# Two-layer graph network: the vector engine reads harmonics and column numbers from the PSUM bank of the sums

## Chip, cores and metric

The kernel runs on one core of a Trainium2 chip. The metric is the device time of one execution in microseconds; the lower, the better. The engines are named as the profile names them: PE (TensorE), DVE (VectorE), ACT (ScalarE), POOL (GpSimd) and SP (SyncE).

## The reference

There are 6,250 nodes with 160 features each (64 scalars, and 32 vectors of 3 components), and 206,250 edges sorted by their destination. Two layers follow one another. In each, every edge takes the mapped features of its source node, multiplies them by weights that a small two-step network (fc1, an activation, fc2) makes from the edge's attributes and by the edge's four harmonics, and the products are summed per destination node. A node step follows: a linear map of the sums, the residual, and a layer norm. All is float32. Of one layer:

```python
h = silu(edge_scalars @ Wfc1 * s1)          # layer 1: relu
w = h @ Wfc2 * s2                           # E x 192: w0 64, w1 64, w2 32, w3 32
e0, e1 = f0[edge_src], f1[edge_src]         # gathered rows: 64 scalars, 32 vectors
sh0, sh1 = sh[:, :1], sh[:, 1:4]            # the four harmonics of an edge
mid0 = w0 * e0 * sh0
mid1 = w3 * einsum('eum,em->eu', e1, sh1) / sqrt(3)
mid2 = w1[:, :, None] * e0[:, :, None] * sh1[:, None, :]
mid3 = w2[:, :, None] * e1 * sh0[:, :, None]
sums = segment_sum(mid, edge_dst)           # layer 0 divides by the count
x = layernorm(x + ...)                      # after a linear map of the sums
```

## The kernel before

The edges are cut into 403 chunks of 512 (4 tiles of 128 edges, an edge to a partition). Each layer goes over its chunks in one software pipeline. Its steps are written out for the first 48 chunks, then run as a loop of 16 chunks per round (`over_steps`), then are written out again. The engines are tied by semaphores alone. For chunk g:

- POOL (`gather`, L593) fetches the source rows, one indirect DMA for each tile, so four for a chunk, into one of four slots of `rows`. In one chunk of 16 (FAR_AT) only three are POOL's; the rows of the fourth tile come one by one over the SP and ACT queues. Before the gathers of chunk g it waits for the products of chunk g-4. The indices are read from `src` in SBUF. A layer has 403 x 4 - 25 = 1,587 gathers.
- PE (`fc1`, L1243; `fc2`, L1256 and L1260) makes the edge weights in PSUM banks 2 to 5; ACT (L667) applies the activation between the two.
- DVE makes in `windows` (L915) a one-hot tile `hot[..., SPH, :]` of 24 columns: the column numbers `iota` compared with each edge's place in the window `dst_rel`. It then does that step's part of the node work, which comes once in 8 chunks and is spread over the steps (in layer 0 in steps 0, 1, 4, 5, 6 and 7 of 8; in layer 1 in steps 0, 1 and 7). Then `spreads` waits for the gathered rows and for the harmonics and runs `sh_times` (L900, rows by harmonics), `spread_hot` (L894, one-hot by harmonics) and `sh_sum` (L905, a reduction). `products` (L937, L941, L945, each twice) multiplies the weights in PSUM by the rows.
- PE (`sum_edges`, L1278 and L1280, in layer 0 L1284 too) multiplies products by one-hots and so sums the edges of a window of 24 nodes into bank 6 or 7 (`win_ps[h]`, h the parity of g). Three steps later `add_sums` on DVE (L957 to L965) adds the window into `acc`.
- The node work: DVE L983 to L1021, PE L1299 to L1320, ACT L679 to L716.

The order of one step on DVE is written out:

```python
if in_range(c - 3, C):
    add_sums(l, c - 3, k - 3)
if in_range(c, C):
    windows(l, c, k)
...                                 # the node work of this step
if in_range(c, C):
    spreads(l, c, k)
    products(l, c, k, 0)
    products(l, c, k, 1)
```

`windows` of chunk g waits until the sums of chunk g-2 are in the bank of the same parity. The harmonics `sph` are loaded by SP for 8 chunks at a time, into two buffers.

Of the kernel before, what the change touches and what calls it, by code (L numbers as in the profile page):

```python
# [22 lines left out]
P = 128  # L23
MUL0, MUL1, VEC = 64, 32, 3
# [4 lines left out]
TILES = 4  # L29
# [3 lines left out]
WIN = 24  # L33
SPH = 4
AB_COLS = SPH * WIN
COUNT_COLS = AB_COLS + 2 * WIN
BLOCKS = 4
BANK = 512
QUAD = 4 * P
# [2 lines left out]
BODY = 8  # L42
# [11 lines left out]
def build(nc, d, n_nodes, n_chunks, n_ntiles):  # L54

    f32, i32 = mybir.dt.float32, mybir.dt.int32
    ALU, ACT = mybir.AluOpType, mybir.ActivationFunctionType
# [6 lines left out]
    n_quads = -(-NT // 4)  # L64
# [35 lines left out]
    with ExitStack() as ctx:  # L100
# [3 lines left out]
        def sem(name):  # L104
            return ctx.enter_context(nc.semaphore(name))
# [16 lines left out]
        iota = sb("iota", [P, WIN])  # L122
# [12 lines left out]
        sph = sb("sph", [P, 2, BODY, TILES, SPH])  # L135
# [4 lines left out]
        hot = sb("hot", [P, 2, TILES, SPH + 1, WIN])  # L140
# [21 lines left out]

        bank = [ctx.enter_context(nc.psum_tensor(f"bank{b}", [P, BANK], f32)) for b in range(8)]
        hid_ps, w_ps, win_ps = bank[0], bank[2:6], bank[6:8]
        node_ps = [bank[1], bank[0]]

        nodew_zeroed, nodew_in, nodew_ready = sem("nodew_zeroed"), sem("nodew_in"), sem("nodew_ready")
# [8 lines left out]
        table_mm, pair_dve, pair_act = sem("table_mm"), sem("pair_dve"), sem("pair_act")  # L176
# [3 lines left out]
        sph_in = [sem(f"sph_in{k}") for k in range(2)]  # L180
# [4 lines left out]
        fc1_done, hidden_ready = sem("fc1_done"), sem("hidden_ready")  # L185
        w_ready, prod_done = sem("w_ready"), sem("prod_done")
        hot_made, hot_ready = sem("hot_made"), sem("hot_ready")
        vec_made, dot_made = sem("vec_made"), sem("dot_made")
        summed, acc_added = sem("summed"), sem("acc_added")
        counted, outside_ready = sem("counted"), sem("outside_ready")  # L190
        total_done = sem("total_done")
# [18 lines left out]
        gen_hot, gen_summed, gen_added, gen_step = sem("gen_hot"), sem("gen_summed"), sem("gen_added"), sem("gen_step")  # L210
# [9 lines left out]
        def reached(n, least):  # L220

            return not isinstance(n, int) or n >= least
# [4 lines left out]
        def chunk_no(l, c):  # L227
            return l * C + c

        def ring(l, k):  # L230

            return (l * C + k) % RING

        def half(l, k):
            return (l * C + k) % 2
# [17 lines left out]
        def group_buf(l, k):  # L253
            return (l * n_groups + k // BODY) % 2

        def group_loads(l, c, k):
            return (c - k % BODY) + (8 * l * n_groups + 16 - 8 * group_buf(l, k))
# [23 lines left out]
        def held(eng, value):  # L281

            return value if isinstance(value, int) else eng.snap(value)
# [95 lines left out]
        def pairs_by(engine, q):  # L379

            return sum(1 for qq, j in pairs if qq <= q and j == engine)
# [415 lines left out]
        def _(dve):  # L797
            steps = [0]

            def own(ins):  # L800

                steps[0] += 1
                ins.then_inc(prep_step, 1)
                dve.wait_ge(prep_step, steps[0])
# [23 lines left out]
            def table_pairs(n):  # L828

                for _ in range(min(n, len(mine))):  # L830
                    p, q = mine.pop(0)
                    n_t = pair_tiles(q, 0)
                    dve.wait_ge(table_mm, 4 * q + n_t)
                    if q >= RING:
                        dve.wait_ge(table0_stored[q % RING], 16 * (q // RING))
                    for i in range(n_t):
                        done = nc.vector.tensor_tensor(
                            rows[:, q % RING, i, :], bank[(2 * p + i) % 8][:, 0:FEAT],
                            node_a[:, 4 * q + i:4 * q + i + 1].broadcast_to([P, FEAT]), ALU.mult)
                    done.then_inc(pair_dve, 1)  # L840
# [22 lines left out]
            for l in range(2):  # L863
# [3 lines left out]
                for m in (1, 2):  # L867
# [4 lines left out]
            nc.vector.tensor_scalar(convw[0][96:128, 0, ALPHA:ALPHA + 1], convw[0][96:128, 0, ALPHA:ALPHA + 1],  # L872
                                    third, None, ALU.mult).then_inc(weights_ready, 1)
            table_pairs(len(mine))

            def count_outside():

# [11 lines left out]
                nc.vector.tensor_scalar(n_outside[:, :], bank[1][0:1, 0:1], -1.0, float(n_slots),  # L889
                                        ALU.mult, ALU.add).then_inc(outside_ready, 1)  # L890

            def spread_hot(h, b, i):

                return nc.vector.tensor_tensor(  # L894
                    hot[:, h, :, 0:SPH, :],
                    hot[:, h, :, SPH:SPH + 1, :].broadcast_to([P, TILES, SPH, WIN]),
                    sph[:, b, i, :, :].unsqueeze(3).broadcast_to([P, TILES, SPH, WIN]), ALU.mult)

            def sh_times(h, slot, b, i):
                return nc.vector.tensor_tensor(  # L900
                    sh_vec[:, h, :, :, :], rows[:, slot, :, MUL0:FEAT].rearrange("p t (m u) -> p t m u", m=VEC),
                    sph[:, b, i, :, 1:SPH].unsqueeze(3).broadcast_to([P, TILES, VEC, MUL1]), ALU.mult)

            def sh_sum(h):
                return nc.vector.tensor_reduce(sh_dot[:, h, :, :],  # L905
# [3 lines left out]
            def windows(l, c, k):  # L909

                g, h, at = chunk_no(l, c), half(l, k), held(dve, c * TILES)
                if reached(g, 2):
                    dve.wait_ge(summed, g - 1)
                    dve.sem_inc(turn["dve"])
                nc.vector.tensor_tensor(  # L915
                    hot[:, h, :, SPH, :], iota[:, :].unsqueeze(1).broadcast_to([P, TILES, WIN]),
                    dst_rel[:, bass.ds(at, TILES)].unsqueeze(2).broadcast_to([P, TILES, WIN]),
                    ALU.is_equal).then_inc(hot_made, 1)

            def spreads(l, c, k):  # L920
                g, h, slot, b, i = chunk_no(l, c), half(l, k), ring(l, k), group_buf(l, k), k % BODY
                dve.wait_ge(rows_in[slot], rows_landed(l, c, k))
                if k == FAR_AT:
                    dve.wait_ge(far_copied, (c - FAR_AT) + (16 * n_far * l + 16))
                dve.wait_ge(sph_in[b], group_loads(l, c, k))
                sh_times(h, slot, b, i).then_inc(vec_made, 1)
                dve.wait_ge(hot_made, g + 1)
                spread_hot(h, b, i).then_inc(hot_ready, 1)
                dve.wait_ge(vec_made, g + 1)
                sh_sum(h).then_inc(dot_made, 1)  # L930

# [23 lines left out]
            def add_window(l, h, nodes):  # L955
                ps = win_ps[h]
                nc.vector.tensor_tensor(acc[0:MUL0, 0, nodes], acc[0:MUL0, 0, nodes], ps[0:MUL0, 0:WIN], ALU.add)  # L957
                if l == 0:
# [6 lines left out]
                return nc.vector.tensor_tensor(acc[D_AT - C_AT:P, VEC, nodes], acc[D_AT - C_AT:P, VEC, nodes],  # L965
                                               ps[D_AT - C_AT:P, AB_COLS + WIN:COUNT_COLS], ALU.add)

# [156 lines left out]
            with dve.If(outside > 0):  # L1124
# [3 lines left out]
                for l in range(2):  # L1128
                    dve.wait_ge(gen_zeroed, l + 1)

                    def general(c, g):
                        tiles = bass.ds(held(dve, c * TILES), TILES)
                        steps_before = held(dve, g * (4 + 2 * n_windows))
                        dve.wait_ge(gen_loaded, 48 * (g + 1))
                        dve.wait_ge(gen_rows, 16 * TILES * (g + 1))
                        sh_times(0, 0, 0, 0).then_inc(gen_step, 1)
                        dve.wait_ge(gen_step, steps_before + 1)
                        sh_sum(0).then_inc(gen_step, 1)
                        nc.vector.tensor_copy(gen_iota[:, :], iota[:, :]).then_inc(gen_step, 1)
                        nc.vector.tensor_copy(gen_dst[:, :], dst_i[:, tiles]).then_inc(gen_step, 1)  # L1140
                        dve.wait_ge(gen_w, g + 1)
                        dve.wait_ge(gen_step, steps_before + 4)
                        multiply(0, 0, 0)
                        multiply(0, 0, 1).then_inc(gen_prod, 1)

                        def window(v, number):

                            nodes = bass.ds(held(dve, v * WIN), WIN)
                            before = held(dve, steps_before + (v * 2 + 4))
                            nc.vector.tensor_tensor(  # L1150
                                hot[:, 0, :, SPH, :], gen_iota[:, :].unsqueeze(1).broadcast_to([P, TILES, WIN]),
                                gen_dst[:, :].unsqueeze(2).broadcast_to([P, TILES, WIN]),
                                ALU.is_equal).then_inc(gen_step, 1)
                            dve.wait_ge(gen_step, before + 1)
                            nc.vector.tensor_scalar(gen_iota[:, :], gen_iota[:, :], float(WIN), None,
                                                    ALU.add).then_inc(gen_step, 1)
                            spread_hot(0, 0, 0).then_inc(gen_hot, 1)
                            dve.wait_ge(gen_step, before + 2)
                            dve.wait_ge(gen_summed, number + 1)
                            dve.sem_inc(turn["dve"])  # L1160
                            add_window(l, 0, nodes).then_inc(gen_added, 1)
                            dve.wait_ge(gen_added, number + 1)
                            dve.sem_inc(turn["dve"])
                        over_windows(dve, g, window)
                        dve.sem_inc(gen_chunk)
                    over_general(dve, l, general)
# [300 lines left out]
```

## Time and profile before

| | us |
|---|---|
| median of 3 runs | 4126.93 |
| lowest and highest | 4125.57, 4129.03 |
| profiled execution, own time | 4123.75 |
| its span, first to last instruction | 4121.9 |
| busy: PE, DVE, POOL | 3649.5, 3405.3, 3089.9 |
| granted TensorE clock, mean | 0.952 |

The time is the span and 1.85 us around it. A group row of the profile gives line, engine, operation, tiles and shapes, count, then busy us and mean ns of one, then the idle time of the engine before them with what ended it. A timeline row gives start and duration in us. The time that POOL spends between two gathers to issue the next isn't counted as busy.

### The profile page before, as it was taken

The numbers are of one execution on the slowest core, as the hardware profiler recorded it, in microseconds if no ns is written. First come the engines' busy times: TensorE is split into PE (matmuls) and PEld (weight loads), VectorE is DVE, ScalarE is ACT, GpSimd is POOL, SyncE is SP. The second block draws the span as 40 slices with busy tenths as digits, with TensorE's granted clock in tenths as the row PEclk, the third lists the DMA queues.
The fourth block names the chain that finished last, engine by engine and source line by source line (L and its number), as shares of the span: only waits on it lengthen the run. The fifth ranks groups of instructions, "written<-read, shape, count | busy, mean of one in ns | idle before, by whom it ended". The sixth has DMA issues, their size and how long they took to land. (4 is left out here: it accounts for less than half of the span.)

```text
span 4121.9 us, 111971 instructions
## 1 busy us (share of the span) xinstructions
PE 3649.5 (89%) x24044; PEld 2970.8 (72%) x24044; DVE 3405.3 (83%) x12542; ACT 670.2 (16%) x1322; POOL 3089.9 (75%) x3198
## 2 busy tenths in 40 slices
PE   8889999898999899898978988888888888889888
PEld 6677777776777777677757777777777777777777
DVE  5788888888888888888877888888888888888887
ACT  1011211111121211112111111111111111111111
POOL 6777777777777777777757777777777777777776
PEclk9999999999999999999989999999999999999998
DMA  5333333333333333333323333333333333333332
GB/s 140 79 86 85 84 85 84 86 83 86 85 84 85 83 87 84 85 85 84 87 61 76 79 78 78 78 78 78 77 78 78 77 78 78 78 77 79 78 79 67
DMA packets 468562, 337.49 MB, mean 82 GB/s; under 512 B 286775, under 2 KB 410838, under 8 KB 468098
## 3 DMA queue, kind: packets, MB, share of 16 engines
q0 software_dynamic: 152880, 260.40, 24.6%
q1 hardware_dynamic: 309058, 70.22, 8.5%
q10 hardware_dynamic: 6160, 2.79, 0.3%
q14 instruction: 429, 3.51, 0.3%
q8 instruction: 35, 0.57, 0.1%
HBM read 312.96 MB, written 16.06 MB: 80 GB/s over the span
## 5 line engine op out<-in xcount | busy, mean ns | idle before, releaser
L593 POOL DMA_INDIRECT rows<-table,src x3174 | 3059.1, 964 | 1012.7 <-issue 883.8
L1278 PE MATMUL bank<-hot,prod 128*128 128x96 f32 x6448 | 1406.1, 301 | 394.8 <-DVE acc L965 360.3
L1278 PEld LDWEIGHTS bank<-hot,prod 128*128 128x128 f32 x6448 | 1022.4, 197 | 601.5 <-DVE prod L945 319.8
L1280 PE MATMUL bank<-hot,prod 128*128 128x48 f32 x6448 | 1148.8, 261 | 0.0
L1280 PEld LDWEIGHTS bank<-hot,prod 128*128 128x128 f32 x6448 | 1013.8, 198 | 0.0
L667 ACT ACTIVATE hidden<-bank 128x256 f32<-128x256 f32 (+1 forms) x806 | 395.0, 490 | 3016.9 <-PE bank L1243 2977.4
L1243 PE MATMUL bank<-attr,fc1w 128*128 128x256 f32 (+1 forms) x1612 | 761.1, 556 | 2.9 <-ACT hidden L667 2.5
L937 DVE TENSOR_TENSOR prod<-bank,rows 128x256 f32<-128x256 f32 x1612 | 676.7, 420 | 104.4 <-PE bank L1260 3.2
L1260 PEld LDWEIGHTS bank<-fc2w,hidden 100*128 100x128 f32 x3224 | 573.6, 198 | 219.8 <-issue 203.1
L900 DVE TENSOR_TENSOR sh_vec<-rows,sph 128x384 f32<-128x384 f32 x806 | 449.7, 558 | 314.1 <-DMA rows<-table,src 307.0
L1256 PE MATMUL bank<-fc2w,hidden 128*128 128x384 f32 x1612 | 626.4, 514 | 0.0
L1260 PE MATMUL bank<-fc2w,hidden 100*128 100x192 f32 x3224 | 613.3, 335 | 0.0
L941 DVE TENSOR_TENSOR prod<-bank,rows 128x192 f32<-128x192 f32 x1612 | 560.8, 348 | 0.0
L905 DVE TENSOR_REDUCE sh_dot<-sh_vec 128x128 f32<-128x384 f32 x806 | 472.5, 586 | 0.0
L894 DVE TENSOR_TENSOR hot<-hot,sph 128x384 f32<-128x384 f32 x806 | 444.5, 551 | 0.0
L1256 PEld LDWEIGHTS bank<-fc2w,hidden 128*128 128x128 f32 x1612 | 328.4, 204 | 144.6 <-issue 18.6
L945 DVE TENSOR_TENSOR prod<-bank,sh_dot 128x64 f32<-128x64 f32 x1612 | 346.5, 215 | 0.0
L1243 PEld LDWEIGHTS bank<-attr,fc1w 128*128 128x128 f32 (+1 forms) x1612 | 236.6, 188 | 28.0 <-ACT hidden L667 4.5
L915 DVE TENSOR_TENSOR hot<-iota,dst_rel 128x96 f32<-128x96 f32 x806 | 208.5, 259 | 53.5 <-PE bank L1284 23.4
L957 DVE TENSOR_TENSOR acc<-acc,bank 64x24 f32 x806 | 130.4, 162 | 121.4 <-issue 115.5
L963 DVE TENSOR_TENSOR acc<-acc,bank 64x72 f32 x806 | 187.7, 233 | 11.0
L965 DVE TENSOR_TENSOR acc<-acc,bank 32x24 f32 x806 | 149.8, 186 | 11.9
(109 smaller groups left out, 1560.8 us busy)
## 6 DMA issues: line engine op xcount, KB each, us to landing
far<-table SPq DMA_DIRECT2D x4000, 0.6 KB
rows<-table,src POOLq DMA_INDIRECT x3174
far<-table ACTq DMA_DIRECT2D x2400, 0.6 KB
attr<-in_attr SPq DMA_DIRECT2D x201, 64.0 KB
attr<-in_attr SPq DMA_DIRECT2D x201, 40.0 KB
sph<-in_sph SPq DMA_DIRECT2D x100, 64.0 KB
x_in_t<-in_xt SPq DMA_DIRECT2D x49, 96.0 KB
rows<-far SPq DMA_DIRECT2D x50, 80.0 KB
```

The costliest lines, as they stand in the source:

```text
L593: return nc.gpsimd.indirect_dma_start(out=rows[:, slot, t, :], out_offset=None, in_=d[f"table{l}"][0:NT * P, :], in_offset=bass.IndirectOf ...
L667: return nc.scalar.activation(hidden[0:n, h, 0:COLS[l]], hid_ps[0:n, 0:COLS[l]], h_func[l], scale=h_scale[l])
L894: return nc.vector.tensor_tensor(hot[:, h, :, 0:SPH, :], hot[:, h, :, SPH:SPH + 1, :].broadcast_to([P, TILES, SPH, WIN]), sph[:, b, i, :, ...
L900: return nc.vector.tensor_tensor(sh_vec[:, h, :, :, :], rows[:, slot, :, MUL0:FEAT].rearrange("p t (m u) -> p t m u", m=VEC), sph[:, b, i, ...
L905: return nc.vector.tensor_reduce(sh_dot[:, h, :, :], sh_vec[:, h, :, :, :].rearrange("p t m u -> p t u m"), AX.X, ALU.add)
L937: nc.vector.tensor_tensor(out[:, :, 0:C_AT].rearrange("p t (s u) -> p t s u", s=2), w[:, :, 0:2 * MUL0].rearrange("p t (s u) -> p t s u", ...
L941: nc.vector.tensor_tensor(out[:, :, C_AT:D_AT].rearrange("p t (m u) -> p t m u", m=VEC), w[:, :, C_AT:C_AT + MUL1].unsqueeze(2).broadcast_ ...
L1243: return mm(hid_ps[0:n, 0:COLS[l]], fc1w[l][:, :], attr[:, b, i, 0:COLS[l]], start=True, stop=True)
L1256: return mm(ps[:, 0:2 * WNUM], hidden[:, h, q * P:(q + 1) * P], fc2w[0][:, :, :].rearrange("p b n -> p (b n)"), start=True, stop=True)
L1260: last = mm(ps[:, t * WNUM:(t + 1) * WNUM], hidden[0:H[1], h, e:e + P], fc2w[1][:, 0, :], start=True, stop=True)
L1278: mm(ps[:, 0:AB_COLS], p[:, 0:C_AT], o[:, 0:SPH, :].rearrange("p b w -> p (b w)"), start=(t == 0), stop=last, skip_group_check=True)
L1280: done = mm(ps[:, AB_COLS:COUNT_COLS], p[:, C_AT:PROD], o[:, 0:SPH + 1:SPH, :], start=False, stop=last, skip_group_check=True)
```

## The change

Banks 6 and 7 have 512 columns. The sums use 168 of them. The change puts two things behind them in both banks: the 16 harmonics of the chunk's four tiles per edge, and the 24 column numbers. The column numbers are copied once, ahead of the layers. The harmonics of each chunk are copied from SBUF by a new DVE `tensor_copy` in `windows`, right behind the comparison; the wait for their load moves there from `spreads`, which now waits for the copy. L915, L900 and L894 read these operands from PSUM. The path for unsorted edges (not run with these inputs) keeps its SBUF operands.

```diff
 COUNT_COLS = AB_COLS + 2 * WIN
+SPH_AT = COUNT_COLS + WIN
+IOTA_AT = SPH_AT + TILES * SPH
...
+        sph_ps = [ps[:, SPH_AT:IOTA_AT].rearrange("p (t m) -> p t m", t=TILES) for ps in win_ps]
+        iota_ps = [ps[:, IOTA_AT:IOTA_AT + WIN] for ps in win_ps]
...
             table_pairs(len(mine))
+            dve.wait_ge(pair_act, pairs_by(1, n_quads))
+            for h in range(2):
+                own(nc.vector.tensor_copy(iota_ps[h], iota[:, :]))
...
-            def spread_hot(h, b, i):
+            def spread_hot(h, harmonics):
                 return nc.vector.tensor_tensor(
                     hot[:, h, :, 0:SPH, :],
                     hot[:, h, :, SPH:SPH + 1, :].broadcast_to([P, TILES, SPH, WIN]),
-                    sph[:, b, i, :, :].unsqueeze(3).broadcast_to([P, TILES, SPH, WIN]), ALU.mult)
+                    harmonics.unsqueeze(3).broadcast_to([P, TILES, SPH, WIN]), ALU.mult)
...
-            def sh_times(h, slot, b, i):
+            def sh_times(h, slot, harmonics):
                 return nc.vector.tensor_tensor(
                     sh_vec[:, h, :, :, :], rows[:, slot, :, MUL0:FEAT].rearrange("p t (m u) -> p t m u", m=VEC),
-                    sph[:, b, i, :, 1:SPH].unsqueeze(3).broadcast_to([P, TILES, VEC, MUL1]), ALU.mult)
+                    harmonics[:, :, 1:SPH].unsqueeze(3).broadcast_to([P, TILES, VEC, MUL1]), ALU.mult)
...
                 nc.vector.tensor_tensor(
-                    hot[:, h, :, SPH, :], iota[:, :].unsqueeze(1).broadcast_to([P, TILES, WIN]),
+                    hot[:, h, :, SPH, :], iota_ps[h].unsqueeze(1).broadcast_to([P, TILES, WIN]),
                     dst_rel[:, bass.ds(at, TILES)].unsqueeze(2).broadcast_to([P, TILES, WIN]),
                     ALU.is_equal).then_inc(hot_made, 1)
+                dve.wait_ge(sph_in[b], group_loads(l, c, k))
+                nc.vector.tensor_copy(sph_ps[h], sph[:, b, k % BODY, :, :]).then_inc(sph_copied, 1)
...
-                dve.wait_ge(sph_in[b], group_loads(l, c, k))
-                sh_times(h, slot, b, i).then_inc(vec_made, 1)
+                dve.wait_ge(sph_copied, g + 1)
+                sh_times(h, slot, sph_ps[h]).then_inc(vec_made, 1)
                 dve.wait_ge(hot_made, g + 1)
-                spread_hot(h, b, i).then_inc(hot_ready, 1)
+                spread_hot(h, sph_ps[h]).then_inc(hot_ready, 1)
```

## Rows read from the trace of the kernel before

**Rows 1.** The waits of POOL: engine, line, releaser: us in total, times, longest.

```profile
POOL rows L593 <- issue: 883.8, 2899, 0.3
POOL rows L593 <- DVE prod L945: 81.9, 269, 0.3
POOL rows L593 <- DMA table<-maps: 26.3, 1, 26.3
POOL rows L593 <- DMA table<-rows: 19.5, 1, 19.5
```

**Rows 2.** The line of the gathers: count, min/median/max ns, first and last start in us.

```profile
L593 POOL DMA_INDIRECT rows<-table,src x3174: 942/946/1411, 50.9 to 4102.4; - x199
```

**Rows 3.** Groups of POOL: whole span, then 130 to 2060, then 2110 to 4100 us.

```profile
L593 POOL DMA_INDIRECT rows<-table,src x3174 | 3059.1, 964 | 1012.7 <-issue 883.8 <-DVE prod L945 81.9 <-DMA table<-maps 26.3
...
L593 POOL DMA_INDIRECT rows<-table,src x1517 | 1469.4, 969 | 462.3 <-issue 419.1 <-DVE prod L945 42.9 <-DMA src<-in_src 0.3
...
L593 POOL DMA_INDIRECT rows<-table,src x1576 | 1511.5, 959 | 480.5 <-issue 441.2 <-DVE prod L945 38.4 <-DMA src<-in_src 0.9
```

**Rows 4.** Timeline, layer 0 from 1352.6 us: start, duration, engine.

```profile
1352.62 0.55 DVE L900 TENSOR_TENSOR sh_vec<-rows,sph 128x384 f32<-128x384 f32 x1
1353.09 0.55 DVE L894 TENSOR_TENSOR hot<-hot,sph 128x384 f32<-128x384 f32 x1
1353.15 1.31 POOL L593 DMA_INDIRECT rows<-table,src  x1 [0.30 <-issue]
...
1354.62 0.35 DVE L941 TENSOR_TENSOR prod<-bank,rows 128x192 f32<-128x192 f32 x1
1354.76 0.95 POOL L593 DMA_INDIRECT rows<-table,src  x1 [0.30 <-issue]
```

**Rows 5.** Timeline, layer 0 from 1005.2 us.

```profile
1005.26 0.55 DVE L894 TENSOR_TENSOR hot<-hot,sph 128x384 f32<-128x384 f32 x1
...
1005.73 0.59 DVE L905 TENSOR_REDUCE sh_dot<-sh_vec 128x128 f32<-128x384 f32 x1
...
1005.98 0.95 POOL L593 DMA_INDIRECT rows<-table,src  x1 [0.30 <-issue]
...
1006.45 0.42 DVE L937 TENSOR_TENSOR prod<-bank,rows 128x256 f32<-128x256 f32 x1
...
1009.21 0.16 DVE L994 TENSOR_TENSOR small<-small,node_a 128x1 f32<-128x1 f32 x1
...
1009.41 0.28 DVE L998 TENSOR_SCALAR small<-bank,small 128x1 f32<-128x1 f32 x1
```

**Rows 6.** Groups of DVE by line, whole span: busy us, mean ns, idle before.

```profile
L937 DVE TENSOR_TENSOR prod<-bank,rows 128x256 f32<-128x256 f32 x1612 | 676.7, 420 | 104.4 <-PE bank L1260 3.2 <-PE bank L1256 0.4 <-DVE sh_dot L905 0.4
...
L900 DVE TENSOR_TENSOR sh_vec<-rows,sph 128x384 f32<-128x384 f32 x806 | 449.7, 558 | 314.1 <-DMA rows<-table,src 307.0 <-issue 0.2
...
L945 DVE TENSOR_TENSOR prod<-bank,sh_dot 128x64 f32<-128x64 f32 x1612 | 346.5, 215 | 0.0
...
L868 DVE COPY convyz<-convw 64x32 f32<-64x32 f32 x4 | 0.5, 177 | 0.1
...
L871 DVE COPY convyz<-ident 64x1 f32<-64x1 f32 x1 | 0.1, 134 | 0.0
```

**Rows 7.** Groups of DVE in 400 to 2000 us (layer 0): L900, L915 and L957.

```profile
L900 DVE TENSOR_TENSOR sh_vec<-rows,sph 128x384 f32<-128x384 f32 x319 | 178.0, 558 | 62.9 <-DMA rows<-table,src 60.3
...
L915 DVE TENSOR_TENSOR hot<-iota,dst_rel 128x96 f32<-128x96 f32 x319 | 82.4, 258 | 30.4 <-PE bank L1284 20.7 <-issue 0.2
...
L957 DVE TENSOR_TENSOR acc<-acc,bank 64x24 f32 x319 | 51.4, 161 | 54.7 <-issue 54.2
```

**Rows 8.** Groups of DVE in 2400 to 4000 us (layer 1): L900.

```profile
L900 DVE TENSOR_TENSOR sh_vec<-rows,sph 128x384 f32<-128x384 f32 x321 | 179.1, 558 | 136.8 <-DMA rows<-table,src 133.4 <-issue 0.2
```

**Rows 9.** Busy us of each engine in the same two stretches, clock and DMA behind.

```profile
400.00:2000.00 1600.00, 1449.38 (x10291) 1148.36 (x10290) 1373.15 (x5224) 307.68 (x638) 1217.31 (x1256) 0.96 0.35 85
2400.00:4000.00 1600.00, 1412.22 (x8683) 1182.97 (x8681) 1316.34 (x4703) 224.27 (x402) 1214.02 (x1267) 0.96 0.32 78
```

More of the change, by code:

```diff
@@ L187, in build @@
         hot_made, hot_ready = sem("hot_made"), sem("hot_ready")
-        vec_made, dot_made = sem("vec_made"), sem("dot_made")
+        vec_made, dot_made, sph_copied = sem("vec_made"), sem("dot_made"), sem("sph_copied")
         summed, acc_added = sem("summed"), sem("acc_added")
@@ L911, in windows @@
                 g, h, at = chunk_no(l, c), half(l, k), held(dve, c * TILES)
+                b = group_buf(l, k)
                 if reached(g, 2):
@@ L915, in windows @@
                 nc.vector.tensor_tensor(
-                    hot[:, h, :, SPH, :], iota[:, :].unsqueeze(1).broadcast_to([P, TILES, WIN]),
+                    hot[:, h, :, SPH, :], iota_ps[h].unsqueeze(1).broadcast_to([P, TILES, WIN]),
                     dst_rel[:, bass.ds(at, TILES)].unsqueeze(2).broadcast_to([P, TILES, WIN]),
                     ALU.is_equal).then_inc(hot_made, 1)
+                dve.wait_ge(sph_in[b], group_loads(l, c, k))
+                nc.vector.tensor_copy(sph_ps[h], sph[:, b, k % BODY, :, :]).then_inc(sph_copied, 1)
             def spreads(l, c, k):
-                g, h, slot, b, i = chunk_no(l, c), half(l, k), ring(l, k), group_buf(l, k), k % BODY
+                g, h, slot = chunk_no(l, c), half(l, k), ring(l, k)
                 dve.wait_ge(rows_in[slot], rows_landed(l, c, k))
@@ L1135, in general @@
                         dve.wait_ge(gen_rows, 16 * TILES * (g + 1))
-                        sh_times(0, 0, 0, 0).then_inc(gen_step, 1)
+                        sh_times(0, 0, sph[:, 0, 0, :, :]).then_inc(gen_step, 1)
                         dve.wait_ge(gen_step, steps_before + 1)
@@ L1156, in window @@
                                                     ALU.add).then_inc(gen_step, 1)
-                            spread_hot(0, 0, 0).then_inc(gen_hot, 1)
+                            spread_hot(0, sph[:, 0, 0, :, :]).then_inc(gen_hot, 1)
                             dve.wait_ge(gen_step, before + 2)
```

## Prediction, made before the changed kernel ran

> **What bounds the kernel now.** I began with the busy shares: PE 89%, DVE 83%, POOL 75%. By them PE sets the pace. They mislead, since the time in which POOL issues a DMA isn't counted as busy. The waits of POOL show it [rows 1]: nothing but the one wait between the layers (26.3 us) is longer than 0.3 us, and 0.3 us is also what a gather takes to be issued when nothing is waited for. The waits put down to the products of DVE have the same 0.3 us, so DVE never holds POOL up. POOL thus runs gathers back to back from 50.9 us to the end of the last one at 4102.4 + 0.95 us, and 18.6 us of tail follow in the span of 4121.9 us. A gather costs its 946 ns [rows 2] and 0.305 us of issue (1012.7 less the 26.3 and the first wait of 19.5 us on the table, over 3,173 [rows 1, 3]). Check: 50.9 + 3174 x 1.251 + 26 + 18.6 = 4066 us. That is 56 us short of the span, and the page says where they are: the gathers' mean is 964 ns where the median is 946 [rows 2, 3]. 3059.1 - 3174 x 0.946 = 56.5 us is the time by which some gathers are stretched, up to 1,411 ns. The stretch is 23 ns a gather in layer 0 and 13 ns in layer 1 [rows 3], so 1587 x 0.023 = 36 us and 1587 x 0.013 = 21 us.
>
> What stretches them shows in the timeline. At 1353.15 a gather starts 0.06 us after L894 did, which has both inputs in SBUF, and lasts 1.31 us. L894 ends at 1353.64; the gather gets longer by 0.36 us, the 0.49 us until then less 0.13 us. The next one, beside L941 (one input in PSUM), lasts 0.95 [rows 4]. So does the one that starts in the midst of L905, as long an instruction with a single SBUF input [rows 5]. 
>
> The Trainium skill (SBUF — State Buffer, Who interferes with whom) has the lock: a DVE instruction with two SBUF inputs contends with a GpSimd instruction that reads SBUF, one with at most one SBUF input doesn't. By that rule, the trace agrees. But the same section infers that a `tensor_tensor` leaves the descriptors of a DMA alone, since these need the write interface; by that the change would save nothing (rival 3), and the 1.31 us beside L894 speaks against it.
>
> **The change, part by part.** (a) L900, L894 and L915 get one input from PSUM. Then none that runs in each chunk has two SBUF inputs; L1021 (49 times) and the one-column L994 still do. POOL gets back up to 56.5 us. Bounds: from the least gather of 942 ns instead of the median it would be 69 us; at the least nothing, if the lock were by something else.
>
> (b) Does a PSUM input make these three longer? No row has just this form. The nearest are the products, which read a bank and SBUF: 420 and 215 ns at 256 and 64 columns [rows 6], a line of 1.07 ns a column on 147 ns. At 384 columns it gives 557, where L900 with two SBUF inputs takes 558; at 96 it gives 250, where L915 takes 258 [rows 7]. I take 0, at best -8 ns. The upper bound comes from L998, one column from a bank with two pointer scalars, 0.28 us, against 0.16 for L994, one column from SBUF [rows 5]: 0.12 us, of which the pointers may be the most.
>
> The Trainium skill (VectorE: DVE Perf Modes, The TRN2 errata) gives 120 cycles of fixed cost with a PSUM source against 58 with SBUF, at 0.96 GHz an estimate of 65 ns more for each of the three. The line through the products disagrees. By the page's figure the sum would be near rival 2.
>
> (c) The new copy of 16 columns. COPY takes 134 ns at one column and 177 at 32 [rows 6], so about 155 ns (bounds 134 and 177); a PSUM output isn't in the trace. Where an independent DVE instruction follows, it starts some 0.08 us before the end of the one ahead (L900 to L894: 0.47 apart at 0.55 us [rows 4]), so the copy costs 0.07 us. Where L900 comes right behind, it must wait for the copy's end. Such a wait costs 0.04 us beyond the end for L998 behind L994, and 0.13 for L937 behind L905 [rows 5], where PE is waited for as well. I take the first: 0.155 + 0.04 = 0.19 us (bounds 0.17 and 0.31). In layer 0 6 of 8 chunks have node work between, in layer 1 3 of 8. In 400 to 2000 us (319 chunks of layer 0) that is 239 x 0.07 + 80 x 0.19 = 32 us; in 2400 to 4000 us 120 x 0.07 + 201 x 0.19 = 47 us. All of it is hidden where DVE waits for rows anyway, and what is queued behind it (the products, and so PE's sums and POOL's slots) has that slack. The wait for the harmonics moves ahead of the node work; the load is a group of 8 chunks ahead and no wait on it shows before. No DMA is added or moved.
>
> (d) Can DVE keep up with a faster POOL? In layer 0, DVE spends 60.3 us waiting for rows in these 1600 us [rows 7], so its own need is 1540, with the copies 1572 us. POOL's need without stretches is 1600 - 1256 x 0.023 = 1571 us. A tie: the copies use up what room there is. A further 20.7 us of wait for PE [rows 7] shrinks when DVE runs later, and PE is idle for 151 us of the 1600 [rows 9]. The four slots of rows buffer the rest: the stall of 3 us at the head of each round, 54.2 us in the window [rows 7], doesn't reach POOL even now. So layer 0 gets its 36 us but for 0 to 4. In layer 1 DVE needs 1600 - 133.4 + 47 = 1514 us against POOL's 1583 [rows 8, 9]: its 21 us come back whole.
>
> (e) Two copies of the column numbers with a wait each, ahead of the layers: 2 x 0.2 us beside DVE's wait for the first gathers. Nothing.
>
> The sum: 4121.9 - 56.5 = 4065.4, with 1.85 us around it 4067; plus 1 us for what the tie in layer 0 may lose, 4068 for the profiled execution. The median lies 3.2 us above the profiled time: 4071.
>
> **Rivals.** 1: DVE becomes the bound in layer 0. At the upper bounds of (c) the copies cost 239 x 0.09 + 80 x 0.31 = 46 us, DVE needs 1586, and the window gains 14 instead of 29 us, the layer 18. With layer 1's 21 the median is 4088. For it: the tie in (d). Against: the wait for PE that gives way. A bit of (b) added would bring it to some 4105.
>
> 2 (the other side): reading PSUM costs time in L900, L894 and L915. With 0.08 us each, 0.24 us a chunk, layer 0's window needs 1572 + 77 = 1649 us, 49 more than now, the layer 62 us; layer 1 needs 1514 + 77 = 1591, still 9 under, a gain of 11. The median is 4178. It decides from the point where layer 0 loses more than layer 1 gains (21 us, 17 in the window): (1617 - 1572)/319 = 0.14 us a chunk, 0.05 us for each of the three. For it only L998; against it the line through the products.
>
> 3: the lock isn't of the two inputs, and the change doesn't do what it says. The stretches stay and the copies are mostly hidden: 4127. Against: L905 and L941 beside undisturbed gathers.
>
> **How the numbers follow.** Forecast 0.70, within 4060 to 4082; rival 1 0.13, up to 4115; more than forecast (the 942 ns) 0.03; rival 3 0.05; rival 2 and whatever else slows DVE 0.09. Below 4058 and above 4100 lie about 2 in 10, so the range is 4058 to 4100. A difference of under 0.2% (8 us) can't be told from none. Faster 0.86, same 0.05, slower 0.09.
>
> **What would show it.** Right: the gathers' mean falls from 964 to 946 or 947 ns, their longest to near 1.0 us, the waits of POOL stay at 0.3 us; L900, L894 and L915 stay at 558, 550 and 258 ns; the copy takes some 155 ns; DVE's waits for rows shrink from 307 to some 150 us, in layer 0 most. Wrong: gathers of over 1.1 us beside L900 or L894 (rival 3), POOL waiting for L945 by more than 0.3 us (rival 1), L900 and L894 at over 0.6 us (rival 2).

## The result and the profile after

The changed kernel takes 4068.89 us in the median of 4 runs (4067.53 to 4070.04), the kernel before 4126.77 beside it; the ratio is 0.9856, 95% interval 0.9844 to 0.9868. That is 1.4% faster. Forecast were 4071 us and a range of 4058 to 4100. The profiled execution took 4070.04 us, its span is 4068.2 us, 53.7 less than before.

The page of the changed kernel, engine POOL: the gathers (now L599) as a group.

```profile
L599 POOL DMA_INDIRECT rows<-table,src x3174 | 3002.4, 946 | 1015.3 <-issue 874.6
```

Their line (count, min/median/max ns), and below it that of the new copy.

```profile
L599 POOL DMA_INDIRECT rows<-table,src x3174: 942/946/1419, 51.3 to 4048.4; - x199
...
L930 DVE COPY bank<-sph x806: 166/168/178, 48.1 to 4050.1; 128x16 f32<-128x16 f32 x162
```

The waits of POOL.

```profile
POOL rows L599 <- issue: 874.6, 2869, 0.4
POOL rows L599 <- DVE prod L957: 91.0, 297, 0.8
POOL rows L599 <- DMA table<-maps: 28.1, 1, 28.1
```

The mean of a gather fell from 964 to 946 ns, the median stayed [rows 2, 3]: the stretches are gone beside the instructions that run in each chunk. The longest gather still takes 1419 ns, against the near 1.0 us that was forecast: it stands beside L888, which has two SBUF inputs and runs once, between the layers.

```profile
2062.96 1.84 DVE L888 SCALAR_TENSOR_TENSOR inside<-dst_rel,inside 128x1612 f32<-128x1612 f32 x1
2064.20 1.42 POOL L599 DMA_INDIRECT rows<-table,src  x1 [28.12 <-DMA table<-maps]
```

3059.1 - 3002.4 = 56.7 us of POOL's busy time went, and the idle time before the gathers rose by 2.6 us, of which 1.8 are in the wait between the layers. With the tail, 0.3 us longer, that is the 53.7 us.

DVE over the whole span. L909 is L900 of before, L903 is L894, L925 is L915.

```profile
L909 DVE TENSOR_TENSOR sh_vec<-rows,bank 128x384 f32<-128x384 f32 x806 | 444.4, 551 | 211.2 <-DMA rows<-table,src 201.4
L903 DVE TENSOR_TENSOR hot<-hot,bank 128x384 f32<-128x384 f32 x806 | 441.0, 547 | 0.0
L925 DVE TENSOR_TENSOR hot<-bank,dst_rel 128x96 f32<-128x96 f32 x806 | 207.7, 258 | 45.7 <-PE bank L1296 19.4 <-issue 1.3
```

A PSUM input made none of them longer: L909 takes 551 ns after 558, L925 258 after 258 [rows 6, 7], and L903 547 after 551. In 400 to 2000 us, layer 0:

```profile
L909 DVE TENSOR_TENSOR sh_vec<-rows,bank 128x384 f32<-128x384 f32 x325 | 178.6, 550 | 4.7 <-DMA rows<-table,src 1.0
L925 DVE TENSOR_TENSOR hot<-bank,dst_rel 128x96 f32<-128x96 f32 x325 | 83.8, 258 | 22.5 <-PE bank L1296 11.3 <-issue 1.1
...
L969 DVE TENSOR_TENSOR acc<-acc,bank 64x24 f32 x325 | 52.9, 163 | 78.3 <-issue 77.9
```

DVE waited 60.3 us for rows here, now 1.0 [rows 7]. All room of DVE in layer 0 is used up. One thing wasn't priced: the stall at the head of a round (the issue time before L969) rose from 54.2 to 77.9 us. In layer 1 (2400 to 4000 us) room is left; the wait was 133.4 us [rows 8]:

```profile
L909 DVE TENSOR_TENSOR sh_vec<-rows,bank 128x384 f32<-128x384 f32 x325 | 179.6, 553 | 117.1 <-DMA rows<-table,src 113.3
```

### The profile page after: what moved, and what is told of

It reads as the page before. It is cut to its first block and busy times, and to the rows that moved or that the text cites. A ratio compares the mean times of both kernels' runs of the same rounds, so it can differ in the third digit from the quotient of the medians.

```text
span 4068.2 us, 112208 instructions
## 1 busy us (share of the span) xinstructions
PE 3626.8 (89%) x24044; PEld 2979.9 (73%) x24044; DVE 3442.8 (85%) x13350; ACT 670.4 (16%) x1322; POOL 3033.3 (75%) x3198
## 5 line engine op out<-in xcount | busy, mean ns | idle before, releaser
L599 POOL DMA_INDIRECT rows<-table,src x3174 | 3002.4, 946 | 1015.3 <-issue 874.6
L1290 PE MATMUL bank<-hot,prod 128*128 128x96 f32 x6448 | 1408.4, 301 | 361.4 <-DVE acc L977 340.1
L1290 PEld LDWEIGHTS bank<-hot,prod 128*128 128x128 f32 x6448 | 1034.5, 198 | 544.1 <-DVE prod L957 234.0
L909 DVE TENSOR_TENSOR sh_vec<-rows,bank 128x384 f32<-128x384 f32 x806 | 444.4, 551 | 211.2 <-DMA rows<-table,src 201.4
L1268 PE MATMUL bank<-fc2w,hidden 128*128 128x384 f32 x1612 | 614.2, 505 | 0.0
L903 DVE TENSOR_TENSOR hot<-hot,bank 128x384 f32<-128x384 f32 x806 | 441.0, 547 | 0.0
L957 DVE TENSOR_TENSOR prod<-bank,sh_dot 128x64 f32<-128x64 f32 x1612 | 346.6, 215 | 0.0
L969 DVE TENSOR_TENSOR acc<-acc,bank 64x24 f32 x806 | 130.9, 162 | 145.7 <-issue 141.2
L925 DVE TENSOR_TENSOR hot<-bank,dst_rel 128x96 f32<-128x96 f32 x806 | 207.7, 258 | 45.7 <-PE bank L1296 19.4
L977 DVE TENSOR_TENSOR acc<-acc,bank 32x24 f32 x806 | 149.8, 186 | 11.7
```

What stands on the lines that cost most here:

```text
L599: return nc.gpsimd.indirect_dma_start(out=rows[:, slot, t, :], out_offset=None, in_=d[f"table{l}"][0:NT * P, :], in_offset=bass.IndirectOf ...
L903: return nc.vector.tensor_tensor(hot[:, h, :, 0:SPH, :], hot[:, h, :, SPH:SPH + 1, :].broadcast_to([P, TILES, SPH, WIN]), harmonics.unsque ...
L909: return nc.vector.tensor_tensor(sh_vec[:, h, :, :, :], rows[:, slot, :, MUL0:FEAT].rearrange("p t (m u) -> p t m u", m=VEC), harmonics[:, ...
L1268: return mm(ps[:, 0:2 * WNUM], hidden[:, h, q * P:(q + 1) * P], fc2w[0][:, :, :].rearrange("p b n -> p (b n)"), start=True, stop=True)
L1290: mm(ps[:, 0:AB_COLS], p[:, 0:C_AT], o[:, 0:SPH, :].rearrange("p b w -> p (b w)"), start=(t == 0), stop=last, skip_group_check=True)
```

## The experiments

Each ratio is against the kernel before, run on the same chip. The changed kernel's is 0.9856. The profiled executions are read by two numbers of one row, the busy time of POOL's gathers and its idle time before them: 3002.4 and 1015.3 us in the changed kernel. A stretch shows in the first, a POOL that must wait for DVE in the second.

**One SBUF operand given back at a time.** x1_sh_sbuf, x2_hot_sbuf, x3_iota_sbuf:

```diff
-                sh_times(h, slot, sph_ps[h]).then_inc(vec_made, 1)
+                sh_times(h, slot, sph[:, group_buf(l, k), k % BODY, :, :]).then_inc(vec_made, 1)
```
```diff
-                spread_hot(h, sph_ps[h]).then_inc(hot_ready, 1)
+                spread_hot(h, sph[:, group_buf(l, k), k % BODY, :, :]).then_inc(hot_ready, 1)
```
```diff
-                    hot[:, h, :, SPH, :], iota_ps[h].unsqueeze(1).broadcast_to([P, TILES, WIN]),
+                    hot[:, h, :, SPH, :], iota[:, :].unsqueeze(1).broadcast_to([P, TILES, WIN]),
```

> The changed kernel, with L900's harmonics read from SBUF again; copy, L894 and L915 as changed. Theory (a gather that starts beside a DVE instruction with two SBUF inputs stands until that ends): some gathers are stretched again, only beside L900, by up to 0.45 us; about a third to a half of the 57 us come back, so 4088 to 4098 us, and no gather beside L894 is longer than 0.96 us. Rival (the gain came from a shift of DVE against POOL, which the copy makes): 4069 us, gathers at 946 ns.

Measured: 4117.44 us in the median, the runs from 4105.58 to 4148.48, ratio 0.9988 (0.9966 to 1.001). The profiled execution took 4105.58 us. Its timeline in layer 0, where L909 alone has two SBUF inputs:

```profile
540.60 0.56 DVE L909 TENSOR_TENSOR sh_vec<-rows,sph 128x384 f32<-128x384 f32 x1
541.07 0.55 DVE L903 TENSOR_TENSOR hot<-hot,bank 128x384 f32<-128x384 f32 x1
541.12 0.95 POOL L599 DMA_INDIRECT rows<-table,src  x1 [0.30 <-issue]
...
819.04 0.55 DVE L909 TENSOR_TENSOR sh_vec<-rows,sph 128x384 f32<-128x384 f32 x1
819.07 1.34 POOL L599 DMA_INDIRECT rows<-table,src  x1 [0.30 <-issue]
```

This is the reading of the stretches in one picture. A gather that starts 0.03 us into L909 takes 1.34 us; one that starts 0.05 us into L903, the same instruction as in [rows 4] but with one input in PSUM, takes 0.95. The group of its gathers:

```profile
L599 POOL DMA_INDIRECT rows<-table,src x3174 | 3037.3, 957 | 1015.8 <-issue 894.2 <-DVE prod L957 70.1 <-DMA table<-maps 30.9
```

34.9 us of stretches came back and 0.5 us of idle time, of a span 35.5 us longer. Counted over all gathers of the trace, the stretches stand beside L909 and next to none beside L903. The price was forecast as a third to a half of the 57 us; it is 61%. The profiled execution is the fastest of the ten and lies 8 us above the forecast of 4088 to 4098, the median 19 us: by the median this one operand costs the whole gain, and the further 12 us aren't in this trace.

> The changed kernel, with L894's harmonics read from SBUF again; the rest as changed. Theory of the two SBUF inputs: gathers stretched beside L894 only, a half to two thirds of the 57 us, 4096 to 4108 us. Rival (shift by the copy): 4069 us.

Measured: 4110.19 us (4108.85 to 4111.48), ratio 0.9956 (0.994 to 0.9973). Beside L903 with two SBUF inputs a gather stands again:

```profile
1199.69 0.55 DVE L903 TENSOR_TENSOR hot<-hot,sph 128x384 f32<-128x384 f32 x1
1199.80 1.27 POOL L599 DMA_INDIRECT rows<-table,src  x1 [0.31 <-issue]
```
```profile
L599 POOL DMA_INDIRECT rows<-table,src x3174 | 3041.3, 958 | 1015.3 <-issue 866.2 <-DVE prod L957 98.2 <-DMA table<-maps 29.9
```

38.9 us are stretches, the span is 38.8 longer, a little above the two thirds and the 4108 us that were the upper end of the forecast. The rival of a mere shift falls with both runs by the length of their gathers: copy and waits are all there. The two parts add up to 74 us, more than the 57 that both cost together before. Counted in the same way, 21 of those 57 us stood beside L900 and 35 beside L894. So what an instruction costs isn't its own: it depends on where the gathers happen to start beside it.

> The changed kernel, with the column numbers of L915 read from SBUF again. Theory: L915 has two SBUF inputs but takes 0.26 us, so a gather that meets it loses at most 0.13 us and few do: 4069 to 4076 us, mean of the gathers 946 to 948 ns. Rival (any meeting costs the same): as many stretched gathers as beside L900, 4085 us or more.

Measured: 4122.13 us (4098.96 to 4141.9), ratio 0.9983 (0.996 to 1.0007): both theories missed. The profiled execution took 4103.81 us:

```profile
L599 POOL DMA_INDIRECT rows<-table,src x3174 | 3012.3, 949 | 1039.7 <-issue 897.7 <-DVE prod L957 86.7 <-DMA table<-maps 33.0
```

The stretches are 9.9 us, near what was forecast for L925 (949 ns against 948 at most). The rest of this execution, 24.4 us, is idle time: POOL waits for DVE. The median is 18 us above this execution, the second fastest of the ten; so the times of x1 and x3 alone don't tell a stretch from a wait, only the traces do. One such place in layer 0:

```profile
1259.86 0.17 DVE L969 TENSOR_TENSOR acc<-acc,bank 64x24 f32 x1 [3.88 <-issue]
...
1264.70 0.21 DVE L957 TENSOR_TENSOR prod<-bank,sh_dot 128x64 f32<-128x64 f32 x1
...
1265.75 0.95 POOL L599 DMA_INDIRECT rows<-table,src  x1 [2.46 <-DVE prod L957]
```

After the stall of 3.88 us at the head of a round POOL has no slack left, stands for 2.46 us and goes on 0.84 us after the products. The tie of layer 0 has tipped to DVE's side. L925 is as long as before, but other instructions start later. One of them is L1000 behind the copy:

```profile
1204.22 0.17 DVE L930 COPY bank<-sph 128x16 f32<-128x16 f32 x1
1204.42 0.16 DVE L1000 TENSOR_SCALAR small<-bank 128x1 f32<-128x1 f32 x1
```

It starts 0.20 us after the copy, where in the changed kernel it is 0.08 (the timelines under x8 show that pair). L1014 behind the copy does the same, and L909 starts 0.39 us after L1029 instead of 0.28, and 0.35 after L1033 instead of 0.23. That is 0.12 us in 4 of 8 chunks of layer 0, 201 x 0.12 = 24 us, as much as the idle time. Why they start later is told under x8.

**The copy alone.** x4_copy_only has the three edits above together: all operands in SBUF, the copy and its waits kept.

> The changed kernel, with all three instructions reading SBUF again; the copies and their waits stay. What the copies cost by themselves. Theory: the stretches are back (mean of the gathers 960 to 970 ns), POOL is the bound by itself and hides the copies: 4120 to 4135 us. Rival (the copies shift DVE out of the gathers' way, and that is the gain): 4070 us. Third (the copies are on the path): above 4140 us.

Measured: 4161.24 us (4157.85 to 4164.04), ratio 1.0081 (1.0064 to 1.0098), slower than the kernel before.

```profile
L599 POOL DMA_INDIRECT rows<-table,src x3174 | 3090.8, 974 | 1014.6 <-issue 858.7 <-DVE prod L957 105.5 <-DMA table<-maps 29.6
```

The time misses the forecast of 4120 to 4135 us and lies where the third theory had it (above 4140). But it isn't that theory, that the copies are on the path: POOL is never held up (idle 1014.6). The stretches grew, by 88.4 us against the changed kernel and 31.7 against the one before. More gathers meet a DVE instruction with two SBUF inputs (358 over 1.0 us, 277 before): the copies shift DVE into the gathers' way, the opposite of the rival's shift. The copies alone cost some 33 us, and the PSUM operands are worth some 93 beside them (1.0081 and 0.9856 of 4127); the 57 us of before are no fixed property of the instructions.

**More or less DVE work.** x5_two_copies adds a second, independent copy; x6_act_copy moves the copy to ACT, and the comparison reads the column numbers from SBUF again, as in x3_iota_sbuf.

```diff
+                nc.vector.tensor_copy(spare_ps[h], sph[:, b, k % BODY, :, :])
                 nc.vector.tensor_copy(sph_ps[h], sph[:, b, k % BODY, :, :]).then_inc(sph_copied, 1)
```

> The changed kernel with a second, independent copy of the harmonics into spare columns ahead of the first, about 0.08 us more of DVE time in each chunk of both layers. Theory (in layer 0 DVE and POOL need the same time, in layer 1 DVE has over 100 us to spare): layer 0 gets longer by up to 403 x 0.08 = 32 us, layer 1 by nothing, 4090 to 4101 us, and POOL shows waits for L957 of over 0.5 us in layer 0. Rival (POOL alone is the bound in both layers, with room): 4069 us.

Measured: 4101.13 us (4079.52 to 4115.8), ratio 0.9932 (0.9906 to 0.9959). Its group and its longest wait for DVE:

```profile
L600 POOL DMA_INDIRECT rows<-table,src x3174 | 3004.7, 947 | 1044.6 <-issue 900.4 <-DVE prod L959 92.9 <-DMA table<-maps 30.6
```
```profile
POOL rows L600 <- DVE prod L959: 92.9, 228, 2.8
```

Busy +2.3, idle +29.3 us. It fits the theory of the tie: 403 x 0.08 = 32 us more work for DVE in layer 0. But two other things moved in layer 0 (130 to 2040 us) as well: the stall at the head of a round fell from 81.8 to 57.7 us, and DVE's waits for PE rose from 21.1 to 38.2 us. They nearly cancel, and the table in the next section takes them all together.

```diff
+            def copy_harmonics(l, c, k):
+                g, h, b = chunk_no(l, c), half(l, k), group_buf(l, k)
+                if reached(g, 2):
+                    act.wait_ge(summed, g - 1)
+                    act.wait_ge(hot_ready, g - 1)
...
+                act.wait_ge(sph_in[b], group_loads(l, c, k))
+                nc.scalar.copy(sph_ps[h], sph[:, b, k % BODY, :, :]).then_inc(sph_copied, 1)
```

> The changed kernel with the copy of the harmonics made by ACT, which waits for the sums of chunk g-2; the column numbers are read from SBUF again. DVE is relieved of some 75 us in all. Theory (POOL is the bound): only the small losses of layer 0 come back, 4064 to 4070 us, and DVE's waits for rows rise from 201 to 260 us or more. Rival (DVE is the bound in layer 0 now): over 10 us faster than the changed kernel, under 4058 us. Against both: the round trip over ACT comes late in chunks without node work, slower than 4075 us.

Measured: 4147.28 us (4140.49 to 4153.4), ratio 1.0062 (1.0045 to 1.0079). The waits of PE show what was overlooked:

```profile
PE bank L1297 <- DVE acc L984: 244.4, 180, 4.4
PE bank L1262 <- ACT hidden L673: 129.9, 174, 1.8
```

The second wait is new; it was 2.5 us. ACT, in order, stands on the sums of chunk g-2 before it can apply the next activation; PE gets it late, and DVE gets PE's sums late: its waits for PE in layer 0 rose from 21.1 to 73.6 us. The idle time before the gathers is 1079.7 us, 64 more. DVE had less work and was later all the same. The stretches beside the comparison, now with two SBUF inputs, and the later starts of x3 are in this time too (mean of the gathers 948 ns), so it isn't the price of ACT's copy alone.

**The place of the code.** x7_pad32, x7_pad64 and x7_pad96 put 32, 64 and 96 one-column memsets of a spare tile ahead of the layers.

```diff
+            for e in range(32):
+                nc.vector.memset(padding[:, e:e + 1], 0.0)
```

> The changed kernel with 32 one-column memsets of a spare tile put on DVE ahead of the layers; nothing in the loops changes. DVE's stall at the head of each round of 16 chunks is 3.9 us in layer 0 of the changed kernel and 2.8 us in layer 1, where the kernel before has 2.7 and 2.8. Theory P (it depends on the place of the loop in the instruction stream): it takes another value in one layer or both, between 2.7 and 5.3 us; with 2.7 in layer 0 the time is 4065 to 4069 us, with 5 us in layer 0 it is over 4080. Theory L (it depends on the length of the loop's body): 3.9 and 2.8 us, 4069 us.

> As the run before with 64 memsets. Theory P: a third value of the stalls, the time by layer 0's: 4065 to 4069 us at 2.7 us, over 4080 at 5 us. Theory L: 3.9 and 2.8 us, 4069 us.

> As the run before with 96 memsets. Theory P: a fourth pair of stalls; the time follows that of layer 0. Theory L: 3.9 and 2.8 us, 4069 us.

Measured: 4095.25 us (ratio 0.993, 0.9907 to 0.9954), 4072.24 (0.9876, 0.986 to 0.9893) and 4068.61 (0.987, 0.9854 to 0.9887). The queue that loads instructions (packets, MB, share) in the changed kernel, then in x7_pad96:

```profile
q14 instruction: 451, 3.69, 0.3%
```
```profile
q14 instruction: 430, 3.52, 0.3%
```

And the stall in layer 0 (130 to 2040 us), changed kernel, then x7_pad96:

```profile
DVE acc L969 <- issue: 81.8, 21, 4.1
```
```profile
DVE acc L972 <- issue: 57.1, 22, 3.0
```

Theory P holds for the stall: the loop is the same, only its place moved, and the stall went from 3.9 to 2.6 us a round, with 21 packets of instructions fewer, about one a round. x7_pad32 has 451 packets too; there part of the stall (17.3 us) stands in the midst of the round, before L980. But the time doesn't follow the stall: x7_pad64 and x7_pad96 have the short one and are no faster than the changed kernel, and x7_pad32 is about 0.7% slower with a sum of stalls like the changed kernel's. x7_pad32 costs 30 us (0.993 against 0.9856); 23.9 us of them are idle time of POOL in the profiled execution. Its stalls are no longer, but DVE waits longer for PE, 38.8 us in layer 0 for the 21.1 of the changed kernel:

```profile
DVE hot L928 <- PE bank L1299: 32.6, 64, 1.5
DVE prod L952 <- PE bank L1271: 6.2, 16, 0.5
```

x7_pad64 has these longer waits too (42.2 us), and the short stalls pay for them. Why PE's sums come later is open.

**The copy first.** x8_copy_first puts the copy ahead of the comparison; x9_copy_first_pad96 has the 96 memsets besides.

```diff
+                dve.wait_ge(sph_in[b], group_loads(l, c, k))
+                nc.vector.tensor_copy(sph_ps[h], sph[:, b, k % BODY, :, :]).then_inc(sph_copied, 1)
                 nc.vector.tensor_tensor(
                     hot[:, h, :, SPH, :], iota_ps[h].unsqueeze(1).broadcast_to([P, TILES, WIN]),
...
-                dve.wait_ge(sph_in[b], group_loads(l, c, k))
-                nc.vector.tensor_copy(sph_ps[h], sph[:, b, k % BODY, :, :]).then_inc(sph_copied, 1)
```

> The changed kernel with the copy of the harmonics ahead of the comparison L925 instead of behind it, so that L925 lies between the copy and L909, which waits for it. Theory (in layer 0 DVE and PE are so full that what DVE needs decides how late it gets): a chunk without node work costs 0.08 us for the copy instead of 0.20, layer 0 keeps more of POOL's slack, and the time is 4064 to 4069 us with DVE's waits for rows over 220 us. Rival (the order is of no matter): 4069 us and 201 us of waits. Against: the copy now stands ahead of L925 in the wait for the sums, and the place of the code changes nothing.

> The same with the 96 memsets ahead of the layers, which shortened DVE's stall at the head of a round of layer 0 from 3.9 to 2.7 us. Both reliefs together give DVE some 2.6 us more room in each round of layer 0: 4064 to 4067 us, the runs within 4 us of each other. Rival: as x8_copy_first.

Measured: 4134.98 us, ratio 1.0023 (1.0014 to 1.0032), and 4087.19 us, 0.9907 (0.9892 to 0.9922). Both forecasts (4064 to 4069 and 4064 to 4067 us) missed, and so did the rival. A swap of two instructions lost all of the gain. The timelines of x8_copy_first and of the changed kernel:

```profile
1257.93 0.18 DVE L926 COPY bank<-sph 128x16 f32<-128x16 f32 x1 [0.45 <-PE bank L1296]
1258.13 0.26 DVE L927 TENSOR_TENSOR hot<-bank,dst_rel 128x96 f32<-128x96 f32 x1
1258.31 0.15 DVE L1000 TENSOR_SCALAR small<-bank 128x1 f32<-128x1 f32 x1
```
```profile
1306.16 0.26 DVE L925 TENSOR_TENSOR hot<-bank,dst_rel 128x96 f32<-128x96 f32 x1
1306.33 0.17 DVE L930 COPY bank<-sph 128x16 f32<-128x16 f32 x1
1306.41 0.15 DVE L1000 TENSOR_SCALAR small<-bank 128x1 f32<-128x1 f32 x1
```

In the changed kernel the next instruction starts 0.08 us after the copy does. In x8_copy_first the comparison starts 0.20 us after it, 0.02 past its end: it is held, with no wait on the copy in the code. The price is 0.12 us in each chunk with node work, 3 of 4 in layer 0: 302 x 0.12 = 36 us. POOL's idle time rose by 65.9; DVE's longer waits for PE in layer 0, 49.4 us after 21.1, make up the rest. In x9_copy_first_pad96 the shorter stalls give some 15 us back, and those waits are 18.5 us. In x8_copy_first POOL waits for the products:

```profile
POOL rows L599 <- DVE prod L957: 144.6, 316, 3.9
```

The Trainium skill (VectorE: DVE Perf Modes, Two Vector instructions with no wait between them) has a rule for it: an instruction waits for all earlier ones to finish when its first input from a memory, or its output into one, starts in another group of 32 partitions than the first input that was last read from that memory, or the output last written there. The comparison reads PSUM at partition 0, the last read of PSUM before it is L977's at partition 96, and the copy doesn't read PSUM. By that rule, the trace agrees; in the changed kernel L925 pays the same hold behind L977, where it was paid before too. The rule fits x3_iota_sbuf as well: there the comparison doesn't read PSUM, so the next to do so at partition 0 is held, L1000 or L1014 behind the copy or L909. L1000 and L1014 read another bank than the copy has just written, so it isn't the reading of a bank just written that holds them.

**A control.** x10_before_pad32 is the kernel before with the 32 memsets.

> The kernel before with the 32 memsets that made the changed kernel 26 us slower. Theory (the kernel before has 7.4 us or more of slack between the products and POOL, so the place of its code can't reach the end): same as the kernel before within 5 us, POOL's longest wait 0.3 us. Rival (the memsets or the place of the code cost by themselves): 10 to 30 us slower than the kernel before.

Measured: 4136.61 us (4135.0 to 4141.96), ratio 1.0028 (1.0018 to 1.0037), 12 us slower.

```profile
L594 POOL DMA_INDIRECT rows<-table,src x3174 | 3070.8, 967 | 1014.3 <-issue 877.1 <-DVE prod L948 87.5 <-DMA table<-maps 27.8
```

POOL is never held up (idle 1014.3, before 1012.7), as forecast. Yet the time isn't the same within 5 us; it falls into the rival's 10 to 30 us. It isn't the memsets' own cost either: the stretches grew by 11.7 us. 355 gathers take over 1.0 us where it was 277; they meet the same two instructions at other times. The forecast had left out that the kernel before is sensitive in this way.

## Why the prediction was right

- The bound: right. POOL runs back to back before and after, and each difference of profiled spans here is that of its busy and idle time to within 1 us.
- (a), two SBUF inputs: right in cause and size, 56.7 us for 56.5. Shown by x1 and x2: the stretches come back with the operand that is given back, and stay away from the instruction that keeps its PSUM input. So rival 3 falls. x4 shows that the copies don't help by themselves. What the stretches add up to isn't fixed: it changes with where the gathers start.
- (b), the PSUM input costs nothing: right, 551 and 258 ns. The estimate of 65 ns more for each, from the Trainium skill (VectorE: DVE Perf Modes, The TRN2 errata), isn't seen, and rival 2 falls.
- (c), the copy: right within 0.02 us. It takes 168 ns for 155, costs 0.08 us where node work follows (0.07 forecast), and L909 starts behind its end as forecast. What the forecast left out: before, L988 and L1002 read PSUM behind the comparison and started 0.29 us after it, past its end; now L1000 and L1014 start 0.25 us after it, with the copy between. In these 2 of 8 chunks the copy costs less than nothing. In layer 1 the waits for rows fell by 20 us where 1583 - 1514 = 69 us were to be left and 113 are; so of all waits for rows 201 us are left and not some 150. Part of it: where L909 waits for rows anyway, a copy takes from that wait only the 0.09 us that it adds (0.17 less 0.08 beside L925), not 0.19, some 20 us in 201 chunks. The rest is open.
- (d), the tie in layer 0: right, and closer than it was priced. DVE's waits for rows went to 1.0 us. The forecast of DVE's need was 1572 us for 319 chunks, 4.93 a chunk; measured are 1599 for 325, 4.92. This agreement is partly luck: the longer stall (+24 us in the window) wasn't foreseen, the smaller wait for PE (11.3 us for 20.7) was only named, and the 2 of 8 chunks of (c) gave some 9 us more (81 times 0.04 us less instead of 0.07 more). x5 and x3 show the tie from above. POOL lost nothing because the four slots of rows held a slack, in the timeline of before 7.4 us or more between the products of chunk g-4 and the gathers of chunk g; in the changed kernel it runs down to nothing in places, with a longest wait of 0.8 us. That is over the 0.3 us that was named as the sign of rival 1, which came no further.
- (e): right; the first gather starts at 51.3 us instead of 50.9.
- The sum: 4068 us were forecast for the profiled execution and 4070 measured. The median was put 3.2 us above it and lies 1.2 below, so of the 2 us between 4071 and 4069 nothing can be read.

Where the variants lose their time can be added up. The table has, for layer 0 (130 to 2040 us), all of DVE's idle time put down to issue (the stalls above all) and to PE; its further work, from the counts above; the sum, less that of the changed kernel; and beside it the idle time of POOL before its gathers, whole span, less the changed kernel's.

| | issue | PE | further work | sum | POOL idle |
|---|---|---|---|---|---|
| changed kernel | 84.5 | 21.1 | | 0 | 0 |
| x7_pad96 | 63.1 | 21.0 | | -21.5 | -3.1 |
| x7_pad64 | 63.5 | 42.2 | | +0.1 | +2.1 |
| x7_pad32 | 81.4 | 38.8 | | +14.6 | +23.9 |
| x9_copy_first_pad96 | 69.1 | 18.5 | 36 | +18.0 | +16.4 |
| x3_iota_sbuf | 82.6 | 26.2 | 24 | +27.2 | +24.4 |
| x5_two_copies | 66.8 | 38.2 | 32 | +31.4 | +29.3 |
| x8_copy_first | 80.1 | 49.4 | 36 | +59.9 | +65.9 |

Each us that DVE loses in layer 0 beyond the changed kernel costs POOL about one; a us that it gains gives next to nothing back. That is the tie, and it explains x3_iota_sbuf and most of x7_pad32, where 9 us stay open.

Open is what makes DVE's waits for PE differ, and with it the wide spread of the runs of x1, x3 and x5 (36 to 43 us). In all of them DVE has little wait for rows left in layer 0 and PE is over 90% busy (1460 of 1600 us in the changed kernel; before it was 1449, but with 60 us of waits for rows left), so a small delay of either is passed on. Within a kernel the granted clock goes with the time: in x1 the fastest run has a mean of 0.948 and the slowest 0.936, in x3 0.943 and 0.938, in x5 0.945 and 0.936; the changed kernel's runs have 0.951 and 0.952. Whether a lower clock makes PE late, or PE's idle time lowers the clock, no run here separates. No variant tried was faster than the changed kernel.

## What to carry to other kernels

Look at the durations of a serial engine's identical instructions: where mean and median differ, the difference times the count is what something else takes from it, and the timeline of the longest ones names it. Here that was a VectorE instruction with both inputs in SBUF beside GpSimd's gathers, and an input in PSUM ended it at no cost in its own length. When such a gain brings two engines to a tie, price what else moves by 0.1 us a step: an instruction put between two others, the order in which PSUM is read at different partitions, a copy on another in-order queue, even code that moves. Then read the waits and not only the times: x1 and x3 have nearly the same ratio (0.9988 and 0.9983) and lost the gain in different ways.

## What the runs showed of the hardware

- A stretch ends with the DVE instruction: 1.34 us for a gather that starts at the start of a 0.55 us instruction, 0.95 us beside an equal one with one input in PSUM.
- The sum of such stretches depends on the phase: 57 us before, 88 in x4_copy_only, 12 us more than before from 32 memsets ahead of the loops.
- The stall at the head of a DVE loop depends on where the loop lies in the instruction stream: 2.6 to 3.9 us in layer 0, with one more packet of instructions a round; in x5_two_copies up to 5.3 us in layer 1.
- Two DVE instructions without a wait between them aren't always overlapped. A copy and the next instruction start 0.08 us apart in the changed kernel, 0.20 us when the next is the first to read PSUM at partition 0 after a read at partition 96 (L927 in x8_copy_first, L1000 in x3_iota_sbuf).
- PE's granted clock falls behind the stall of a round. In x3_iota_sbuf PE was busy 0.50 of the 4 us from 1256 us; from 1262 to 1266 us the granted clock was 0.50, the level of 1.2 GHz, and from 1270 us 1.00 again. Two matmuls of L1290 take 0.71 us in x1_sh_sbuf at 542 us (granted 0.50) and 0.43 us at 820 us (1.00).
